# Attention products as pairs on two halves of TensorE's partitions, with scores in five stacked slots instead of six

**Profiler page.** The page is one execution under the profiler, slowest core; times in us unless marked ns, Lnnn a source line. Parts: engine busy times, 40 slices in busy tenths (PEclk is TensorE's granted clock), DMA queues, the critical chain, the costliest instruction groups (busy, mean ns, idle before and its releaser), DMA issues.

```text
span 370.4 us, 6653 instructions
## 1 busy us (share of the span) xinstructions
PE 358.4 (97%) x2029; PEld 299.8 (81%) x2029; DVE 273.2 (74%) x447; ACT 226.2 (61%) x324; POOL 118.7 (32%) x211
## 2 busy tenths in 40 slices
PE   8979997999999999999999999999999999999994
PEld 6859656888888888888888888888888888888883
DVE  3696886986798779777987796878976987645443
ACT  2685658656765776357656863566667663676610
POOL 6196402141217213605090308032624081003000
PEclk9999999999999999999999999999999999999998
DMA  7823001000012001200110012000210010002000
GB/s 202 197 85 86 4 0 64 0 0 2 1 39 82 2 0 43 78 0 0 38 53 29 0 38 70 10 2 1 59 59 0 22 34 0 0 19 58 0 2 6
DMA packets 16450, 12.84 MB, mean 35 GB/s; under 512 B 8816, under 2 KB 14440, under 8 KB 16432
## 3 DMA queue, kind: packets, MB, share of 16 engines
q1 hardware_dynamic: 15436, 11.48, 11.0%
q10 hardware_dynamic: 996, 1.14, 1.1%
HBM read 10.31 MB, written 0.25 MB: 29 GB/s over the span
## 4 chain that ended last, share of the span: by engine, by line
PE 77%; DMA 9%; issue 5%; POOL 3%; SPq 2%; DVE 2%; ACT 2%; POOLq 0%; DVEq 0%; ACTq 0%
PE sc L1254 30%; PE acc L1254 30%; PE mx L1254 13%; DMA ctx_nat<-in_ctx_dram 4%; DMA rsum_all<-rsum_dram 2%; PE mx L1340 2%; DMA u_norm<-u 2%; SPq L476 2%; DMA rsum_dram<-rsums 1%; POOL cn_lo L576 1%; POOL phi L541 1%; DVE max_part L1030 1%; POOL u L586 1%; ACT p_full L789 0%; POOL x_sb L546 0%
## 5 line engine op out<-in xcount | busy, mean ns | idle before, releaser
L789 ACT ACTIVATE p_full<-sc 125x896 f32<-125x896 f32 x95 | 87.5, 921 | 98.9 <-PE sc L1254 98.7
L1047 DVE TENSOR_TENSOR p_lo<-p_full,p_hi 125x896 fp32r<-125x896 f32 x95 | 105.4, 1109 | 18.7 <-ACT p_hi L794 17.6
L1030 DVE TENSOR_REDUCE max_part<-mx 128x1 f32<-128x500 f32 x147 | 96.0, 672 | 17.7 <-PE mx L1254 15.9
L794 ACT ACTIVATE p_hi<-sc 125x896 fp32r<-125x896 f32 x95 | 86.7, 912 | 0.0
L1254 PE MATMUL acc<-p_hi,cn_hi 125*97 125x448 f32 x192 | 72.6, 378 | 0.0
L1254 PE MATMUL sc<-q_hi,ct_hi 97*125 97x448 f32 x192 | 72.2, 376 | 0.0
L1254 PE MATMUL sc<-q_hi,ct_lo 96*125 96x448 f32 x192 | 70.5, 367 | 0.0
L1254 PE MATMUL acc<-p_lo,cn_hi 125*97 125x448 f32 x192 | 70.2, 365 | 0.0
L1254 PE MATMUL sc<-q_lo,ct_hi 96*125 96x448 f32 x192 | 70.1, 365 | 0.0
L1254 PE MATMUL acc<-p_hi,cn_lo 125*97 125x448 f32 x192 | 70.1, 365 | 0.0
L1254 PE MATMUL mx<-ct_hi,q_hi 96*128 96x500 f32 x153 | 59.5, 392 | 0.7 <-ACT ct_hi L739 0.7
(11 more groups left out here) (238 smaller groups left out, 386.4 us busy)
## 6 DMA issues: line engine op xcount, KB each, us to landing
ctx_nat<-in_ctx_dram SPq DMA_DIRECT2D x8, 562.5 KB
rsum_all<-rsum_dram SPq DMA_DIRECT2D x7, 336.0 KB, 3.1
u_norm<-u SPq DMA_DIRECT2D x14, 56.0 KB, 2.1
wq_nat<-in_L_xattn_Wq_dram ACTq DMA_DIRECT2D x1, 512.0 KB, 5.4
wo_nat<-in_L_xattn_Wo_dram SPq DMA_DIRECT2D x1, 512.0 KB, 8.3
u_norm<-u SPq DMA_DIRECT2D x14, 28.0 KB, 2.0
wk_nat<-in_L_xattn_Wk_dram ACTq DMA_DIRECT2D x1, 384.0 KB, 4.2
wv_nat<-in_L_xattn_Wv_dram SPq DMA_DIRECT2D x1, 384.0 KB, 6.8
```

The costliest lines, as they stand in the source:

```text
L789: act.activation(p_full[t % 2][:].rearrange("k (s q) -> k s q", s=2), sc[t % 2][0:KP, :, 0:QH], ACT.Exp)
L794: act.activation(p_hi[t % 3][:].rearrange("k (s q) -> k s q", s=2), sc[t % 2][0:KP, :, 0:QH], ACT.Exp).then_inc(phi_ready, 1)
L1030: dve.tensor_reduce(max_part[:, j, c:c + 1], mx[at % 2][:, 0:KC], AX.X, ALU.max).then_inc(mx_freed, 1)
L1047: dve.tensor_tensor(p_lo[t % 3][:], p_full[t % 2][:], p_hi[t % 3][:].bitcast(F32), ALU.subtract).then_inc(plo_ready, 1)
```

**Old kernel.**

- time of three runs: 377.47 us (372.3 to 378.94)
- the profiled execution: 372.42 us, span 370.4 us
- TensorE busy, matmuls: 358.4 us (97%), 2029 instructions
- VectorE busy: 273.2 us (74%)
- ScalarE busy: 226.2 us (61%)
- GpSimd busy: 118.7 us (32%)
- one sequence, 186 to 219 us: TensorE 33.00 us, VectorE 26.47 us, ScalarE 21.92 us of 33.00
- granted TensorE clock, mean: 0.997

**Reference program.**

```python
x = layernorm(x + self_attention(x))        # x: (8, 56, 128), favor+ features
q = (x @ Wq) in 16 heads of 64; k = ctx @ Wk; v = ctx @ Wv      # ctx: (8, 1500, 96)
attn = softmax(q k^T * 64**-0.5)            # per sequence and head: 56 x 1500
x = layernorm(x + (attn @ v) @ Wo + bo)
x = layernorm(x + down(silu(gate(x)) * up(x)))
```

**Modification.**

- Every product of the loop's tiles is cut by partitions into a part on partitions 0-63 and one on 64-127, issued alternately, so that the two of a pair lie on different halves of the array and write different PSUM banks.
- Scores: the three products by 96 channels are 288 rows (and the row of maxima). Copies by DMA place channels 64 to 95 of the keys and of the low queries at partitions 96 to 127, so that one matmul holds two remainders of 32, and channels 0 to 63 at 64 to 127 for half the columns (k_low, q_low). A tile then has 10 half matmuls, five pairs, where six whole ones were.
- Context sums: 12 half matmuls per tile, six pairs. One phase sums the low partitions into columns half 0 and the high ones into half 1 (two tiles behind), the other the reverse (three tiles behind).
- A maximum is a low and a high half matmul set among the others of a phase; the high one waits on a semaphore for the completion of the low one (max_begun). The 21 maxima go to tiles 2 to 9, three each in tiles 3 to 7.
- The second half of acc is copied to u by VectorE, the first by ScalarE. VectorE's p_lo stands ahead of the transposes' low parts in tiles 0 and 1. All four context transposes stand at the head of tiles 0 and 1.
- The last tile of the last sequence keeps whole matmuls.

```diff
--- before.py
+++ after.py
@@ -56,22 +56,27 @@
 MAXES = [(j, c) for c in range(3) for j in range(QT)]
 
 
+LOW, HIGH = slice(0, 64), slice(64, 128)
+FIRST, SECOND_SUMS, SECOND, FIRST_SUMS, PLACES = 10, 20, 30, 40, 50
+MAX_PLACES = ([(2, FIRST), (2, FIRST_SUMS)] + [(t, p) for t in range(3, 8) for p in (FIRST, SECOND_SUMS, FIRST_SUMS)]
+              + [(t, p) for t in (8, 9) for p in (SECOND_SUMS, FIRST_SUMS)])
+
+
 def ring_plan(prep, output):
 
     plan = {}
     if prep:
-        for u, at in enumerate([(0, 0), (0, 2), (1, 0), (1, 2)]):
+        for u, at in enumerate([(0, 0), (0, 1), (1, 0), (1, 1)]):
             plan[at] = ("transpose", u)
-        places = sorted([(t, p) for t in range(2, 10) for p in (1, 3)] + [(t, 2) for t in range(2, 7)])
-        for at, what in zip(places, MAXES):
+        for at, what in zip(MAX_PLACES, MAXES):
             plan[at] = ("max", what)
-        plan[(10, 3)] = ("maxrow", None)
+        plan[(10, SECOND - 1)] = ("maxrow", None)
     if output:
-        plan[(7, 2)] = ("out", None)
-        plan[(9, 2)] = ("x2T", None)
-        plan[(10, 0)] = ("gate", None)
-        plan[(10, 1)] = ("up", None)
-        plan[(11, 2)] = ("down", None)
+        plan[(8, 0)] = ("out", None)
+        plan[(9, SECOND - 1)] = ("x2T", None)
+        plan[(10, SECOND - 3)] = ("gate", None)
+        plan[(10, SECOND - 2)] = ("up", None)
+        plan[(11, SECOND - 1)] = ("down", None)
...
+        k_low = [sb("k_low0", [128, NCTX], F32R)]
+        q_low = [sb("q_low0", [128, QH], F32R)]
...
+            def copy_queries(par):
+
+                sp.dma_start(q_lo[par][C:128, :].bitcast(F32), q_hi[par][64:C, :].bitcast(F32)).then_inc(queries_copied[par], 16)
+                sp.dma_start(q_low[par][HIGH, :].bitcast(F32), q_hi[par][LOW, QH:Q].bitcast(F32)).then_inc(queries_copied[par], 16)
+
+            def copy_keys(par, units, copied):
+
+                keys = slice(TW * units[0], TW * (units[1] + 1))
+                sp.dma_start(ct_hi[par][C:128, keys].bitcast(F32), ct_hi[par][64:C, keys].bitcast(F32)).then_inc(copied[par], 16)
+
+            def copy_low_keys(par):
+
+                sp.dma_start(k_low[par][HIGH, :].bitcast(F32), ct_hi[par][LOW, :].bitcast(F32)).then_inc(keys_copied[par], 16)
+
+            def copy_halves(b, par):
+
+                sp.wait_ge(qhi_ready, b + 1)
+                copy_queries(par)
+                sp.wait_ge(cthi_ready, TU * b + 2)
+                copy_keys(par, (0, 1), keys_begun)
+                sp.wait_ge(cthi_ready, TU * b + TU)
+                copy_keys(par, (2, 3), keys_copied)
+                copy_low_keys(par)
+
...
+                if load:
+                    copy_halves(b + 2, par)
...
+            after(sp, "pe", ("kv", PAIRS - 1))
+            for unit in range(TU):
+                after(sp, "act", ("cthi", unit))
+            copy_keys(0, (0, 1), keys_begun)
+            copy_keys(0, (2, 3), keys_copied)
+            copy_low_keys(0)
+            sp.wait_ge(qhi_ready, 1)
+            copy_queries(0)
             sp.wait_ge(maxrow_ready, 1)
             place_maxima(0)
+            copy_halves(1, 1)
...
+                done("pool", pool.memset(q_all[C:C + 1, 1:B], 0.0), "q_zero")
...
+                act.activation(u[:, 0:QH], acc[0:C + 1, 0, 0:QH], ACT.Copy).then_inc(u_ready, 1)
...
-                dve.tensor_copy(q_hi[par][0:C, :], q_all[:, b, :]).then_inc(qhi_ready, 1)
+                after(dve, "pool", "q_zero")
+                dve.tensor_copy(q_hi[par][:], q_all[:, b, :]).then_inc(qhi_ready, 1)
+
+            def collect(b):
+
+                dve.wait_ge(pv_done, KT * (b + 1))
+                dve.wait_ge(unorm_ready, b + 1)
+                if not (isinstance(b, int) and b == 0):
+                    dve.wait_ge(moved, 16 * len(MOVED) * b)
+                dve.tensor_copy(u[:, QH:Q], acc[0:C + 1, 1, 0:QH]).then_inc(u_ready, 1)
 
             def work(b, par, base, prep, pair, landed):
                 plan = ring_plan(prep, pair is not None)
@@ -1112,8 +1175,9 @@
                         after(dve, "act", ACT_SETUP[-1])
                     queries_hi(b + 1, 1 - par)
                 for t in range(KT):
-                    for p in range(4):
-                        if p == 2 and not (isinstance(b, int) and b == 0 and t == 0):
+                    exp_place = 0 if t < 2 else SECOND_SUMS
+                    for p in range(PLACES):
+                        if p == exp_place and not (isinstance(b, int) and b == 0 and t == 0):
                             exp_lo(KT * b + t - 1, (t - 1) % KT)
...
+                    if t == 1 and not (isinstance(b, int) and b == 0):
+                        collect(b - 1)
...
-            def max_scores(b, par, slot, at, j, c):
-
+            def max_low(b, par, slot, at, j, c):
 
                 ring(slot)
                 pe.wait_ge(qhi_ready, b + 1)
-                pe.wait_ge(cthi_ready, TU * (b + 1))
-                mm(mx[at % 2][:, 0:KC], q_hi[par][0:C, 128 * j:128 * j + 128],
-                   ct_hi[par][0:C, KC * c:KC * c + KC]).then_inc(mx_filled, 1)
+                pe.wait_ge(cthi_ready, TU * b + (2 if c == 0 else TU))
+                mm(mx[at % 2][:, 0:KC], q_hi[par][LOW, 128 * j:128 * j + 128], ct_hi[par][LOW, KC * c:KC * c + KC],
+                   True, False).then_inc(max_begun, 1)
+
+            def max_high(b, par, at, landed, j, c):
+
+                pe.wait_ge(max_begun, len(MAXES) * (b - 1) + MAXES.index((j, c)) + 1)
+                pe.wait_ge(keys_begun[par], 16 * landed)
+                if c:
+                    pe.wait_ge(keys_copied[par], 32 * landed)
+                rows = slice(64, C + 1)
+                mm(mx[at % 2][:, 0:KC], q_hi[par][rows, 128 * j:128 * j + 128], ct_hi[par][rows, KC * c:KC * c + KC],
+                   False, True).then_inc(mx_filled, 1)
 
             def turn_maxima(b, slot, at):
                 ring(slot)
@@ -1359,13 +1434,36 @@
 
                 dst = sc[t % 2][0:KP, half, 0:QH]
                 cols, keys = slice(QH * half, QH * half + QH), slice(KP * t, KP * t + KP)
-                mm(dst, ct_hi[par][:, keys], q_hi[par][:, cols], True, False)
-                mm(dst, ct_lo[par][:, keys], q_hi[par][0:C, cols], False, False)
-                last = mm(dst, ct_hi[par][0:C, keys], q_lo[par][:, cols], False, True)
-                if isinstance(g, int) and g == KT * B - 1:
-                    last.then_inc(last_scores, 1)
-                elif half:
-                    last.then_inc(scores_ready, 1)
+                mm(dst, ct_hi[par][0:C, keys], q_hi[par][0:C, cols], True, False)
+                mm(dst, ct_lo[par][:, keys], q_hi[par][:, cols], False, False)
+                mm(dst, ct_hi[par][0:C, keys], q_lo[par][0:C, cols], False, True).then_inc(last_scores, 1)
+
+            def scores_low(t, par, half, n):
+
+                dst = sc[t % 2][0:KP, half, 0:QH]
+                cols, keys = slice(QH * half, QH * half + QH), slice(KP * t, KP * t + KP)
+                k, q = ((ct_hi, q_hi), (ct_lo, q_hi), (ct_hi, q_lo))[n]
+                return mm(dst, k[par][LOW, keys], q[par][LOW, cols], half == 0 and n == 0, half == 1 and n == 2)
+
+            def scores_high(t, par, half, n):
+
+                dst = sc[t % 2][0:KP, half, 0:QH]
+                cols, keys = slice(QH * half, QH * half + QH), slice(KP * t, KP * t + KP)
+                rows = slice(64, C + 1)
+                if n == 0:
+                    return mm(dst, ct_hi[par][HIGH, keys], q_lo[par][HIGH, cols], half == 1, False)
+                if n == 1:
+                    return mm(dst, k_low[par][HIGH, keys], q_low[par][HIGH, :], False, False)
+                return mm(dst, ct_lo[par][rows, keys], q_hi[par][rows, cols], False, half == 0)
+
+            def part_sum(t, par, half, high, n):
+
+                dst, cols = acc[0:C + 1, half, 0:QH], slice(QH * half, QH * half + QH)
+                rows = slice(64, KP) if high else LOW
+                c, p = ((cn_hi, p_hi), (cn_lo, p_hi), (cn_hi, p_lo))[n]
+                first = half == high
+                return mm(dst, c[par][rows, t], p[t % 3][rows, cols], t == 0 and n == 0 and first,
+                          t == KT - 1 and n == 2 and not first)
 
             def context_sum(t, par, half):
 
@@ -1416,50 +1514,114 @@
 
                 if part == 0:
                     pe.wait_ge(plo_ready, KT * b + t + 1)
-                    if t == 0:
-                        pe.wait_ge(nat_ready, b + 1)
-                if t == 0:
-                    wait(pe, u_ready, 2 * b - 1 + part if not (isinstance(b, int) and b == 0) else 0)
                 context_sum(t, par, part)
 
             def work(b, par, base, prep, pair, landed):
                 plan = ring_plan(prep, pair is not None)
                 number = slots(plan)
 
...
+                def begin_max(t, p):
+                    if (t, p) in plan:
+                        at = number[(t, p)]
+                        max_low(b + 1, 1 - par, base + at, at, *plan[(t, p)][1])
+
```

(151 more changed lines are left out.)

17 lines of the change are left out of this document (8 added, 9 removed).

**After the run.** The kernel now needs 5.9% more time.

The changed kernel took 396.2 us in the median (392.51 to 398.0, 4 runs), the kernel before 374.94 us beside it. The ratio is 1.059, with an interval of 1.052 to 1.066: 6% slower, where 367 us was forecast as the likeliest. The profiled execution took 395.76 us.

What follows compares the result with a forecast made beforehand. TensorE, busy 97% of the span, was taken to bound the loop. A gain of 20 us less 6, 3 and about 1 us left 10 us, so 377.5 us became 367 us, range 357 to 378 us.

Steps and rivals of the forecast that it cites:

- A pair costs one slot, and a tile of ten half scores and twelve half sums costs eleven slots: Loop tiles: scores fall from six slots to five, sums stay six; saves 0.21 us in 95 tiles, 20 us.
- The second half of each maximum waits 0.04 us, 6 us in all: At 147 maxima, the high half, due 0.42 us after the low, waits for its completion: some 0.04 us each, 6 us.
- In tiles with three maxima VectorE has 2.8 to 2.9 us of work against TensorE's 2.9 us, so nothing is gained and about 1 us lost in all: Tiles with three maxima: VectorE's maxima and p_lo take 2.8 to 2.9 us, TensorE 2.9; about 1 us lost in all.
- At each sequence's change 0.4 us, 3 us in all: At sequence changes, four transposes wait for low parts and last sums for their first phase: 0.4 us, seven times, 3 us.
- The two waits that the forecast did name: At each sequence's change: transposes waiting for low parts behind p_lo (1.1 us), last sums for their first phase; 0.4 us.
- The way to the other side that was named: Waits between halves empty both pipelines: 0.2 us at 147 maxima and 190 phases, 67 us, about 425 us; slower 0.15.

**Why the prediction was wrong.**

The main cause of the outcome is the split of each maximum into a low and a high half, in a ring of two PSUM banks that TensorE fills and VectorE empties. Before, a bank was full 0.39 us after its matmul began; with the high half started 0.56 us after the low one, it is full after 0.94 to 1.05 us. In a tile with three maxima that gives a circle of fill (1.05 us), reduction (0.6), p_lo (the low part of the exponentials, 1.0 to 1.1) and reduction (0.7): 3.40 us a tile, where 3.13 us was measured before and TensorE's own work is 2.92 us (2.24 us for the pairs, 0.225 for each maximum). TensorE's weight loads waited 13.8 us in all for VectorE's reductions, 0.2 us before the change. Three measurements bear it out. With VectorE's reduction reading half of the columns and TensorE's instructions the same, most of these tiles fell to 2.95 us and the kernel from 396.2 to 381.4 us: TensorE alone is not what takes 3.4 us. In the kernel before the change, raising the "full" signal of a maximum two to four matmuls later, with no half matmul of the attention products and VectorE's work the same, made these tiles 3.70 us and cost 22.3 us. And with p_lo cut in two halves set between the reductions, a little more work for VectorE, the complete changed kernel took 389.2 us: the amount of VectorE's work does not explain it either.

Point by point:

- **"A pair costs one slot, and a tile of ten half scores and twelve half sums costs eleven slots": right.** In the last sequence a tile took 2.24 us instead of 2.45 us, the 0.21 us that was forecast. In a tile with two maxima it was 2.72 instead of 2.91 us. The Trainium skill, "TensorEngine Tiling (Array Packing)", section Key Properties, says that different tiles of the array can load weights and multiply in parallel; with that the trace agrees: two score matmuls on the two halves start within 0.02 us.
- **"The second half of each maximum waits 0.04 us, 6 us in all": the time lost was sized about right, but it was the wrong thing to size.** The high half was due 0.42 us after the low one and started 0.56 us after it. A tile with two maxima takes 2.72 us, where its eleven slots and two maxima make 2.24 + 2 x 0.225 = 2.69 us: 0.015 us for each. What counts is not when TensorE can go on but for how long the bank is held.
- **"In tiles with three maxima VectorE has 2.8 to 2.9 us of work against TensorE's 2.9 us, so nothing is gained and about 1 us lost in all": the step that failed.** It compared two sums of busy time. Both engines had slack at 3.40 us (in the tile shown in the trace VectorE stood 0.39 us ahead of a reduction, and TensorE's weight loads 0.49 us ahead of the next maximum) and each waited for the other. The step should have followed the banks round: taken, full, read, free, taken. In sequences 1 to 6 the 30 steps with three maxima took 100.2 us, 3.34 us each (the first two of every five are 3.2 to 3.3, the others 3.4), which is 12.6 us more than at 2.92; for all 35 that makes some 15 us. Halving the reductions gave back 8.8 of the 12.6 us.
- **"At each sequence's change 0.4 us, 3 us in all": too small, because a turn from half to whole matmuls was priced at nothing.** A whole product between pairs costs 0.37 us, measured by whole maxima among pairs (4.05 us a tile instead of 2.95 with three). The changed kernel has three turns in each of seven sequences (two groups of transposes, the row of maxima) and three more in each of the three with an output stage: 30 x 0.37 = 11 us, an estimate from that run. The interval from tile 0 to 1, with transposes in both kernels, went from 2.99 to 3.13 us, where the pairs alone would have brought it down by 0.2. The Trainium skill, "TensorEngine Tiling (Array Packing)", section Key Properties, says that changing the tiling mode drains the engine. The trace agrees: 0.30 us from the last pair to the first whole matmul, where the pitch is 0.205. The two waits that the forecast did name came too, one larger and one seldom. The last sums behind their own first phase are in the next point; the transposes waited for the low parts only behind an output stage, 1.0 us at each of two.
- **The way to the other side that was named ("waits between halves empty the two pipelines, 0.2 us at each maximum and two phases of each tile") was real, but in two places of a sequence and not in every tile.** Where other work stands between the two phases the wait costs nothing that can be seen: 2.24 us a tile. At a sequence's tile 1 the second phase of the last sums stands directly behind its first, and in tile 2 the second scores behind the first ones. Each lost 0.32 us, and the step from tile 1 to 2 of the last sequence, without a maximum or transpose, took 2.88 us instead of 2.24. Seven such sequences make 4.5 us, an estimate from that one step.

The balance is made for the two profiled runs, whose spans are 370.4 and 394.0 us, 23.6 us apart. The pairs gained 20 us. The ring lost some 15 us, the turns 11 us (an estimate), and the two phases that directly follow their first ones 4.5 us. In each of the three output sequences the step from tile 9 to 10 grew from 4.31 to 6.05 us. One turn stands in it for gate, up and the row of maxima together, and TensorE stood 0.55 us ahead of that row, as gate, up and row share the two banks and VectorE had not read gate's: 1.7 us in all. Setting the three apart left the time at 396.3 us. The step from tile 0 to 1 behind an output stage grew from 3.2 to 4.3 us, twice: the second pair of transposes waited 1.0 us for VectorE's low parts, 2.0 us in all (the view of the waits):

```profile
PE mx L1431 <- DVEq L1137: 1.7, 3, 0.6
PE mx L1406 <- DVE ct_lo L970: 2.0, 2, 1.0
```

The loop starts 3.7 us later (first exponential at 62.37 us instead of 58.65), with a granted clock of 0.89 from 20 to 36 us of the setup where it was 1.00 before. In the variants of the changed kernel the loop began anywhere from 59.0 to 63.0 us, so part of that is not the change's. At the start of the loop TensorE stood for 1.1 us (64.65 to 65.78), and behind it the granted clock, the column after the five busy times, was 0.66 for 5 us, some 1.7 us lost:

```profile
66.00:71.00 5.00, 4.94 (x30) 4.22 (x30) 2.66 (x5) 2.17 (x3) 0.00 (x0) 0.66 0.61 143
```

All these make 21 us slower; about 3 us of the 23.6 have no place.

**What to carry to other kernels.**

A ring of buffers between two engines has a price of its own: the time from taken to full, plus the reader's work up to the read that frees the buffer that is needed next. Cutting a product into halves for a denser array lengthens the first term, and two engines with slack can then wait in a circle; follow the buffers round before comparing busy times. And if part of a loop is turned to half-array pairs, count the whole-array products left between them: each turn cost 0.37 us here, almost two slots of 0.205 us. And where the second half of a product waits for the first, set other work between them: without it a phase lost 0.32 us here, with it nothing.

**What was not expected of the hardware.**

- Two half matmuls on different partition halves and banks of 448 columns cost one slot, 0.205 us, though the kernel issues 1,079 more matmuls: a tile of eleven pairs took 2.24 us, one of twelve whole matmuls 2.45 us.
- A turn from half to whole matmuls and back cost 0.37 us: 0.095 ahead of the whole one, 0.2 behind it and 0.075 at the second pair.
- An fp32 matmul by the identity of 125 columns stood in the trace as two matmuls 0.1 us apart, a transpose of the same columns as one; six transposes and their turn took less time than twelve such matmuls without one.
- The granted clock was 0.66 in the 5 us behind a wait of 1.1 us at the loop's start in the changed kernel. With p_lo in two halves the same wait (1.12 us) stood there and the clock was 1.00 from 60 to 76 us, so the wait alone does not settle it.
